# A Mamba and FFN block on one core: all four quarters of a tile's within-chunk products in one run, with new call orders and a new bank table

## The chip, the cores and the metric

One core of one Trainium2 chip runs the whole kernel. The metric is device time in microseconds (us). Engines: TensorE (PE; PEld is its weight load), VectorE (DVE), ScalarE (ACT), GpSimd (POOL), and SyncE (SP), which issues transfers.

## The reference

The input x is (2, 512, 256): two batches of 512 tokens. Cut to what matters:

```python
xn = layernorm(x)
z, xBC, dt = split(xn @ W_in.T)                 # 512, 768, 32 columns
xs, B, C = split(silu(causal_conv4(xBC)))       # 512, 128, 128 columns
dt = clip(softplus(dt + dt_bias), .001, .1)     # 32 heads of 16 columns
decay = exp(cs[l] - cs[s]) for l >= s           # cs: running sum of -dt * exp(A_log) in a chunk
y_intra = sum over s of (C[l].B[s]) * decay[l, s] * dt[s] * x[s]
state = state * exp(cs_last) + sum over s of exp(cs_last - cs[s]) * dt[s] * x[s] * B[s]
y = y_intra + exp(cs[l]) * C[l] . state_before + D * x
attn = rmsnorm(y * silu(z)) @ W_out.T
ffn = (silu(xn @ gate * gs) * (xn @ up * us)) @ down * ds
out = x + attn + ffn
```

## The kernel before

The tokens are cut into eight tiles of 128 (n = 0 to 7, four to a batch), each of two chunks of 64 (e = 0, 1). Weights and activations are split into a high and a low part (`w_hi`, `w_lo`, `xn_hi`, `xn_lo`), and a product takes three or two matmuls per piece of 128 rows.

Each engine runs a list of calls written out by hand, and each call waits on semaphores for what it reads and for the buffer that it writes. TensorE's list (from L815) has 222 calls, ScalarE's begins at L1171, VectorE's at L1628, GpSimd's at L464. Nothing reorders a list: a call that waits holds up all that stand behind it on its engine.

The calls of TensorE, with their lines: `turn_xn` (L592, transposes of xn), `dt_projection` (L613), `convolved(n, b)` and `gates(i, b)` (both L624, six matmuls of 512 columns: the x, B, C part and the z part of the input projection), `turn_dt`, `sums_of_da`, `cumulative_da` (running sums of dt * A), `gate_up(k)` and `down(k)` (L668, L682, the FFN, k = 0 to 23), `turn_tokens(n)` (L592) and `tokens_of_b(n)` (L592 and L707), `segments(n, q)` (L717, the exponents cs[l] - cs[s] for a quarter of the heads), `chunk_states(n)` (L729), `from_states(n)` (L741, C . state), `within_chunks(n, m)` (L753, quarter m of y_intra), `turn_inter(n)` (L762, adds the part from the states), `out_projection(n, half)` (L785, and L773 for the last tile), `sum_of_squares(n)` (L803) and `sum_of_last_squares()` (L796).

A tile's way after `segments(n, q)`: ScalarE `exp_segments(n, q)` (L1162, in place in the bank), VectorE `mix_tile(n, q)` (L1563), TensorE `within_chunks(n, q)`; with `turn_inter(n)` the bank "y" is full. Then VectorE `add_skip(n)` (L1601), GpSimd `gated(n)` (L438), ScalarE `y_high(n)` (L1097) and `squares(n)` (L1169), VectorE `y_low(n)` (L1577), GpSimd `sum_quarters` and `sum_halves`, TensorE `out_projection` and `sum_of_squares`, VectorE `mean_square(n)`, GpSimd `reciprocal_rms(n)` (L455), VectorE `result(n)` (L1625), GpSimd `add_ffn(n)` (L417), SP `store(n)`. The last tile has `gate_last(0)`, `gate_last(1)` (L1591, L1593, VectorE: an addition and a multiply for each half) in place of `add_skip` and `gated`, and its `result` comes after its `add_ffn`. An FFN piece k goes `gate_up`, ScalarE `gate` (L1133), VectorE `times_up_gate` (L1539) and `times_up` (L1547), ScalarE `fuse_high` (L1140), GpSimd `fuse_low` (L410), `down`; then VectorE `ffn_result` (L1610).

At the head VectorE takes the statistics (L1378, L1384), `variance_eps` (L1390), four `layer_norm` calls for batch 0 (L1399), `weights_low` (L1404, the low parts of three groups of weights after ScalarE's `weights_high`, L1039), `exponent_bits` and `magic_numbers` (L1412, L1417, the rounding of the FFN weights, which GpSimd finishes in `add_magic` and `take_magic`, L366, L371) and the convolution's `tap(b, n, k)` (L1450), whose first one is ScalarE's `last_tap(n, b)` (L1075). ScalarE also runs `w_out_normed` (L1083), `exp_dt` and `log_dt` (L1064, L1068), `silu_z` (L1124) and `silu_conv` (L1118).

The table `BANKS` says which results take each of the eight PSUM banks and in which order. A TensorE call that opens a bank waits for the reader of the bank's user before it:

```python
def claim(name, n=0):
    k, before, _ = JOB[name, n]
    if before:
        pe.wait_ge(*read_out(*before))
    return bank[k]
```

`read_out` (L255) names the reader: `mix_tile` for "seg", `times_up` for "gu", `exp_dt` for "dt", `cs_remainder` for "csT", the state's addition `next_state` for "s", `scale_inter` for "inter", the skip addition for "y" (for the last tile, the one of both halves).

One quarter of the products within chunks, called four times for a tile:

```python
def within_chunks(n, m):
    to = claim("y", n) if m == 0 else bank_of("y", n)
    if m == 0:
        pe.wait_ge(xdiag_ready, 4 * n + 4)
    pe.wait_ge(mix_ready, 4 * n + m + 1)
    for e in range(2):
        for i in range(GM):
            g = m * GM + i
            at = m * P + e * LC
            pe.matmul(to[32 * i:32 * (i + 1), at:at + LC], xdiag[:, n % 2, e, 32 * g:32 * (g + 1)],
                      mix[:, n % 2, g, e * LC:(e + 1) * LC],
                      start=(m == 0 and e == 0), stop=False, skip_group_check=True)
```

Each such matmul is two instructions in the profile, so a call is 16. Before, the list has two quarters, other calls, and two quarters for each tile.

Of the kernel before, what the change touches and what calls it, by code (L numbers as in the profile page):

```python
# [30 lines left out]
    [("xn_0", 0), ("conv_5", 0), ("btcb", 0), ("xtok", 0), ("gu", 3), ("gu", 6), ("z_0", 1), ("inter", 0),  # L31
     ("seg", 3), ("cs", 1), ("seg", 9), ("seg", 10), ("seg", 14), ("seg", 16), ("y", 3), ("gu", 20), ("out", 3),
     ("seg", 23), ("gu", 22), ("xtok", 7), ("seg", 31)],
    [("xn_1", 0), ("conv_4", 0), ("xn_0", 1), ("btcb", 1), ("gu", 0), ("conv_0", 1), ("conv_2", 1), ("gu", 9),
     ("s", 1), ("xtok", 2), ("seg", 4), ("inter", 1), ("xtok", 4), ("out", 0), ("out", 1), ("gu", 21), ("s", 11),
     ("s", 13), ("inter", 6), ("seg", 28), ("seg", 30), ("gu", 23)],
    [("dt", 0), ("z_0", 0), ("conv_2", 0), ("cs", 0), ("gu", 4), ("xtok", 1), ("conv_3", 1), ("gu", 13), ("gu", 15),
     ("seg", 6), ("csT", 1), ("seg", 8), ("z_3", 1), ("seg", 13), ("y", 2), ("inter", 3), ("seg", 18), ("seg", 20),
     ("s", 10), ("s", 12), ("seg", 25), ("y", 6), ("out", 5)],
    [("conv_0", 0), ("btcb", 2), ("s", 2), ("seg", 7), ("y", 1), ("seg", 11), ("btcb", 5), ("xtok", 5), ("seg", 19),  # L40
     ("gu", 17), ("gu", 19), ("inter", 4), ("xtok", 6), ("seg", 22), ("btcb", 7), ("seg", 24), ("seg", 26),
     ("out", 4), ("out", 6), ("squares", 7)],
    [("z_1", 0), ("dtok", 0), ("conv_5", 1), ("dt", 1), ("gu", 7), ("gu", 10), ("seg", 1), ("seg", 5), ("s", 3),
     ("btcb", 3), ("z_2", 1), ("seg", 12), ("s", 6), ("seg", 17), ("y", 4), ("y", 5), ("seg", 27), ("seg", 29),
# [26 lines left out]
def mamba_and_ffn_block(nc, x, w_bcdt, w_x, w_z, params, w_out_t, consts, seg_s, seg_l, gate_w, up_w, down_w, down_scale, out):  # L71
# [20 lines left out]
    with ExitStack() as ctx:  # L92
# [254 lines left out]
        def _(pool):  # L347
# [117 lines left out]
            reciprocal_std(0)  # L465
            add_magic(0, 0)
            take_magic(0, 0)
            add_magic(0, 1)
            add_magic(0, 2)
            take_magic(0, 1)  # L470
            take_magic(0, 2)
# [1466 lines left out]
```

## Time and profile before

| | |
|---|---|
| median of 3 runs | 154.72 us (154.71 to 156.14) |
| profiled execution | 154.87 us |
| its span | 153.1 us |
| TensorE busy | 139.4 us (91%), 1491 matmuls |
| VectorE busy | 128.3 us (84%), 247 instructions |
| ScalarE busy | 109.5 us (72%), 214 instructions |
| GpSimd busy | 106.5 us (70%), 119 instructions |

The span runs from the first to the last instruction of the program; the time has about 1.8 us more around it. Matmuls overlap, and their ends are modelled, so a single matmul's recorded length is more than what it adds to a run. In the chain that ended last each piece is listed with its start, its length and the engine and line that it ran on.

### The profile page before, as it was taken

What the parts mean: (1) busy time and instruction counts of PE and PEld (TensorE: products, weight loads), DVE (VectorE), ACT (ScalarE), POOL (GpSimd) and SP (SyncE); (2) the same over time, 40 slices, a digit from 0 to 9 for tenths busy, and PEclk for the clock granted to TensorE, in tenths of its full rate; (3) what the DMA queues carried; (4) which work ended last, traced back from release to release, by engine and by line L of the source; (5) the groups of instructions that cost most, each with busy time, mean ns of one, the idle gap of its engine ahead of it and who ended that gap; (6) DMA issues with size and microseconds to landing.
All of it is one profiled execution on the core that took longest, in us unless ns stands there. A gap on an engine that the chain in (4) does not pass through costs nothing.

```text
span 153.1 us, 4006 instructions
## 1 busy us (share of the span) xinstructions
PE 139.4 (91%) x1491; PEld 109.6 (72%) x1491; DVE 128.3 (84%) x247; ACT 109.5 (72%) x214; POOL 106.5 (70%) x119
## 2 busy tenths in 40 slices
PE   0496699969999999999999999999999999999990
PEld 0384487837888998868855876666997647877990
DVE  0887989999999985999989888799779788999761
ACT  3242979975799999999999889885952368873210
POOL 1207964993598856466387858785899689998863
PEclk9999999999999999999999999999999999999999
DMA  4999722100000100000000010000000004000022
GB/s 152 363 388 397 229 103 103 63 6 0 0 6 0 36 15 4 0 2 13 4 0 13 4 26 19 15 4 13 4 0 0 4 8 145 1 4 0 9 69 69
DMA packets 8115, 8.77 MB, mean 57 GB/s; under 512 B 3696, under 2 KB 6768, under 8 KB 8096
## 3 DMA queue, kind: packets, MB, share of 16 engines
q1 hardware_dynamic: 7536, 8.03, 15.7%
q10 hardware_dynamic: 560, 0.49, 1.0%
q8 instruction: 12, 0.20, 0.6%
q14 instruction: 7, 0.06, 0.1%
HBM read 7.27 MB, written 1.25 MB: 56 GB/s over the span
## 4 chain that ended last, share of the span: by engine, by line
PE 85%; DVE 4%; DMA 3%; issue 2%; ACT 2%; POOL 1%; POOLq 0%; ACTq 0%; DVEq 0%
PE bank L624 17%; PE bank L668 16%; PE bank L682 8%; PE bank L785 7%; PE bank L753 6%; PE bank L717 6%; PE bank L729 6%; PE bank L741 5%; PE bank L592 4%; DMA const<-in_consts 3%; PE bank L589 3%; PE bank L762 2%; DVE xbc L1450 2%; PE bank L707 1%; DVE xn_lo L1423 1%
## 5 line engine op out<-in xcount | busy, mean ns | idle before, releaser
L1450 DVE SCALAR_TENSOR_TENSOR xbc<-bank,par,xbc 128x511 f32<-128x511 f32 (+2 forms) x36 | 25.5, 739 | 1.0 <-ACT xbc L1075 0.7
L410 POOL TENSOR_TENSOR fuse_lo<-fuse,fuse_hi 128x256 fp32r<-128x256 f32 x24 | 17.9, 748 | 8.9 <-ACT fuse_hi L1140 8.9
L1162 ACT ACTIVATE bank<-bank 128x512 f32<-128x512 f32 x32 | 18.2, 585 | 6.3 <-PE bank L717 6.1
L1563 DVE TENSOR_TENSOR mix<-bank,btcb 128x512 f32<-128x512 f32 x32 | 21.3, 684 | 1.6 <-ACT bank L1162 1.3
L428 POOL TENSOR_TENSOR xn<-state,decay_all 128x512 f32<-128x512 f32 x12 | 13.0, 1087 | 6.2 <-DVE state L1512 3.2
L1156 ACT ACTIVATE xdiag<-xdt 64x256 f32<-64x256 f32 x32 | 13.3, 414 | 2.7 <-PE bank L762 2.1
L1133 ACT ACTIVATE fuse<-bank,half_gscale 128x256 f32<-128x256 f32 x24 | 11.1, 468 | 4.8 <-PE bank L668 3.4
L624 PE MATMUL bank<-xn_hi,w_hi 128*128 128x512 f32 x40 | 13.1, 408 | 1.3 <-issue 1.3
L1539 DVE SCALAR_TENSOR_TENSOR fuse<-fuse,bank 128x256 f32<-128x256 f32 x24 | 9.9, 414 | 4.7 <-ACT fuse L1133 4.5
L682 PE MATMUL bank<-down_q,fuse_hi 128*128 128x256 f32 x48 | 13.8, 311 | 0.0
L668 PE MATMUL bank<-xn_hi,gate_q 128*128 128x256 f32 x48 | 13.5, 304 | 0.0
L717 PE MATMUL bank<-at_l,at_s 76*128 76x128 bf16 x128 | 12.6, 221 | 0.0
L717 PEld LDWEIGHTS bank<-at_l,at_s 76*128 76x128 bf16 x128 | 7.9, 99 | 6.5 <-DVE mix L1563 1.6
L624 PE MATMUL bank<-xn_hi,w_lo 128*128 128x512 f32 x40 | 12.6, 394 | 0.0
L624 PE MATMUL bank<-xn_lo,w_hi 128*128 128x512 f32 x40 | 12.5, 395 | 0.0
L668 PE MATMUL bank<-xn_hi,up_q 128*128 128x256 f32 x48 | 12.5, 282 | 0.0
L668 PE MATMUL bank<-xn_lo,up_q 128*128 128x256 f32 x48 | 12.5, 282 | 0.0
L668 PE MATMUL bank<-xn_lo,gate_q 128*128 128x256 f32 x48 | 12.5, 282 | 0.0
L682 PE MATMUL bank<-down_q,fuse_lo 128*128 128x256 f32 x48 | 12.4, 280 | 0.0
L1547 DVE SCALAR_TENSOR_TENSOR fuse<-bank,guscale,fuse 128x256 f32<-128x256 f32 x24 | 11.5, 480 | 0.5
L438 POOL TENSOR_TENSOR sz<-skipped,sz 128x512 f32<-128x512 f32 x7 | 9.9, 1413 | 2.6 <-DVE skipped L1601 2.4
L1075 ACT ACTIVATE xbc<-bank,par 128x512 f32<-128x512 f32 x12 | 9.3, 775 | 3.2 <-PE bank L624 3.0
(149 smaller groups left out, 424.4 us busy)
## 6 DMA issues: line engine op xcount, KB each, us to landing
out<-x_sb SPq DMA_DIRECT2D x8, 128.0 KB, 1.8
x_sb<-in_x SPq DMA_DIRECT2D x3, 256.0 KB, 8.0
xbc<-in_gate_w SPq DMA_DIRECT2D x1, 768.0 KB, 7.8
xbc<-in_up_w SPq DMA_DIRECT2D x1, 768.0 KB, 9.7
sz<-in_down_w SPq DMA_DIRECT2D x1, 768.0 KB, 12.6
at_s<-in_seg_s SPq DMA_DIRECT2D x2, 304.0 KB
at_l<-in_seg_l SPq DMA_DIRECT2D x2, 304.0 KB
mix<-in_w_x SPq DMA_DIRECT2D x1, 512.0 KB, 6.2
```

What stands on the lines that cost most here:

```text
L410: pool.tensor_tensor(fuse_lo[:, k % 3, :], fuse[:, k % 3, :], fuse_hi[:, k % 3, :].bitcast(F32), ALU.subtract).then_inc(lo_ready, 1)
L428: pool.tensor_tensor(decayed[:, c % 2, :].rearrange("p (h q) -> p h q", q=HP), state[:, c % 3, :].rearrange("p (h q) -> p h q", q=HP), by_ ...
L624: last = pe.matmul(to[:, :], w[:, k, col:col + P], a[:, b, k, :], start=(n == 0), stop=(n == len(products) - 1))
L668: last = pe.matmul(to[:, at:at + SH], q[:, kt, i * P:(i + 1) * P], part[:, b, kt, half * SH:(half + 1) * SH], start=(n == 0), stop=(n == 2 ...
L682: last = pe.matmul(to[:, t * DIM:(t + 1) * DIM], part[:, k % 3, t * P:(t + 1) * P], down_q[:, i, :], start=(i == 0 and t == 0 and part is ...
L717: last = pe.matmul(to[:, i * P:(i + 1) * P], at_s[n % 2][:, GM * q + i, :], at_l[n % 2][:, GM * q + i, :], start=True, stop=True)
L1133: act.activation(fuse[:, k % 3, :], src[:, 0:SH], ACT.Tanh, scale=half_gscale[:, i:i + 1]).then_inc(gate_ready, 1)
L1156: act.activation(pick(xdiag[j * LC:(j + 1) * LC, n % 2, e, :])[:, :, j, :], pick(xdt[e * LC:(e + 1) * LC, n % 2, :])[:, :, j, :], ACT.Copy ...
L1162: act.activation(src[:, :], src[:, :], ACT.Exp).then_inc(seg_exp, 1)
L1450: dve.scalar_tensor_tensor(out=xbc[:, b, i, k:S], in0=src[:, 0:S - k], scalar=convw[:, i, TAPS - 1 - k:TAPS - k], in1=xbc[:, b, i, k:S], o ...
L1547: dve.scalar_tensor_tensor(out=fuse[:, k % 3, :], in0=bank_of("gu", k)[:, SH:2 * SH], scalar=guscale[:, k % NI:k % NI + 1], in1=fuse[:, k ...
L1563: dve.tensor_tensor(mix[:, n % 2, GM * q:GM * (q + 1), :], bank_of("seg", 4 * n + q)[:, :].rearrange("p (g t) -> p g t", g=GM), cb.unsquee ...
```

## The change

The four `within_chunks` calls of a tile stand in one loop for all eight tiles, so that 64 matmuls follow one another where there were 32 and 32. The lists of all four computing engines and the table `BANKS` are written anew around this; no function is changed, and each list holds the same calls as before. SP's list is the same. Cut to the parts that the text speaks of:

```diff
 BANKS = [
-    [("xn_0", 0), ("conv_5", 0), ("btcb", 0), ("xtok", 0), ("gu", 3), ("gu", 6), ("z_0", 1), ("inter", 0),
...
+    [("xn_0", 0), ("dt", 0), ("z_0", 0), ("conv_1", 0), ("csT", 0), ("conv_1", 1), ("gu", 8), ("gu", 11), ("gu", 13),
...
+     ("inter", 1), ("btcb", 4), ("out", 1), ("xtok", 6), ("seg", 22), ("btcb", 7), ("seg", 26), ("s", 14)],
...
         GpSimd
...
             reciprocal_rms(6)
+            reciprocal_rms(7)
             add_ffn(6)
             add_ffn(7)
-            reciprocal_rms(7)
...
         TensorE
...
-            within_chunks(0, 0)
-            within_chunks(0, 1)
-            gate_up(14)
-            within_chunks(0, 2)
-            within_chunks(0, 3)
+            for i in range(4):
+                within_chunks(0, i)
             gate_up(15)
...
             tokens_of_b(3)
-            within_chunks(1, 0)
-            within_chunks(1, 1)
             tokens_of_b(4)
-            within_chunks(1, 2)
-            within_chunks(1, 3)
             segments(2, 0)
+            for i in range(4):
+                within_chunks(1, i)
+            segments(2, 1)
             turn_inter(1)
...
+            for i in range(4):
+                within_chunks(5, i)
+            segments(6, 1)
             turn_inter(5)
-            segments(6, 1)
-            down(17)
-            gate_up(22)
+            segments(6, 2)
             from_states(6)
-            segments(6, 2)
-            within_chunks(6, 0)
-            within_chunks(6, 1)
             segments(6, 3)
             down(18)
             segments(7, 0)
             down(19)
-            turn_tokens(7)
             segments(7, 1)
-            within_chunks(6, 2)
-            within_chunks(6, 3)
-            segments(7, 2)
-            turn_inter(6)
-            segments(7, 3)
             out_projection(4, 0)
             out_projection(4, 1)
+            segments(7, 2)
+            sum_of_squares(4)
             chunk_states(7)
-            sum_of_squares(4)
+            for i in range(4):
+                within_chunks(6, i)
+            segments(7, 3)
+            turn_inter(6)
+            from_states(7)
             out_projection(5, 0)
             out_projection(5, 1)
-            from_states(7)
-            within_chunks(7, 0)
-            within_chunks(7, 1)
+            for i in range(4):
+                within_chunks(7, i)
             sum_of_squares(5)
+            turn_inter(7)
             gate_up(23)
             down(20)
-            within_chunks(7, 2)
-            within_chunks(7, 3)
             down(21)
-            turn_inter(7)
             out_projection(6, 0)
             out_projection(6, 1)
+            sum_of_last_squares()
+            sum_of_squares(6)
             down(22)
-            sum_of_squares(6)
+            down(23)
             out_projection(7, 0)
-            down(23)
             out_projection(7, 1)
-            sum_of_last_squares()
...
         ScalarE
...
             weights_high("z", 0)
             weights_high("z", 1)
+            w_out_normed(0)
+            w_out_normed(1)
             last_tap(0, 0)
-            w_out_normed(0)
+            w_out_normed(2)
             exp_dt(0)
+            w_out_normed(3)
             log_dt(0)
+            silu_z(0, 0)
             last_tap(1, 0)
-            for i in range(1, 4):
-                w_out_normed(i)
+            silu_z(1, 0)
             last_tap(2, 0)
-            silu_z(0, 0)
             last_tap(3, 0)
...
         VectorE
...
             token_stats(0, 3)
+            weights_low("bcdt", 0)
             mean_and_variance(0, 2)
+            weights_low("bcdt", 1)
             mean_and_variance(0, 3)
             variance_eps(0)
-            weights_low("bcdt", 0)
-            weights_low("bcdt", 1)
+            weights_low("x", 0)
+            half_scales()
             layer_norm(0)
+            weights_low("x", 1)
             layer_norm(1)
-            half_scales()
+            exponent_bits(0)
             layer_norm(2)
+            magic_numbers(0)
+            layer_norm(3)
             both_scales()
-            layer_norm(3)
-            weights_low("x", 0)
-            exponent_bits(0)
-            weights_low("x", 1)
-            magic_numbers(0)
-            minus_a()
+            token_stats(1, 0)
             xn_low(0, 0)
+            token_stats(1, 1)
             xn_low(0, 1)
-            token_stats(1, 0)
-            token_stats(1, 1)
+            token_stats(1, 2)
             weights_low("z", 0)
             weights_low("z", 1)
...
+            gate_last(0)
+            gate_last(1)
             times_up_gate(23)
-            result(4)
             times_up(23)
             result(5)
-            gate_last(0)
-            gate_last(1)
             mean_square(6)
+            mean_square(7)
             result(6)
             ffn_result(6)
             ffn_result(7)
-            mean_square(7)
             result(7)
```

The lines that name an engine only say whose list follows. At the end of ScalarE's list `fuse_high(23)` stands before `squares(7)`, as before.

## Rows read from the trace of the kernel before

**Rows 1.** Busy time in one stretch: length, then PE, PEld, DVE, ACT, POOL, PEclk, DMA.
```profile
60.00:106.00 46.00, 46.00 (x595) 33.49 (x597) 40.92 (x76) 42.20 (x83) 30.67 (x34) 1.00 0.04 9
```

**Rows 2.** The chain that ended last, its head: start, length, engine and line.
```profile
18.73 10.29 PE bank L624 x42
...
46.64 1.01 PE bank L613 x32
```

**Rows 3.** VectorE's instructions in order of time, the head: start, length, line, tiles.
```profile
7.14 0.73 DVE L1399 TENSOR_SCALAR xn<-x_sb,meanvar,rstd 128x256 f32<-128x256 f32 x2 [0.19 <-POOL rstd L351]
...
8.65 0.41 DVE L1399 TENSOR_SCALAR xn<-x_sb,meanvar,rstd 128x256 f32<-128x256 f32 x1
8.97 0.68 DVE L1404 TENSOR_TENSOR w_lo<-mix,w_hi 128x512 fp32r<-128x512 f32 x1
10.00 0.96 DVE L1412 TENSOR_SCALAR state<-xbc 128x1536 uint32<-128x1536 uint32 x1 [0.35 <-DMA xbc<-in_gate_w]
...
15.38 3.25 DVE L1404 TENSOR_TENSOR w_lo<-mix,w_hi 128x512 fp32r<-128x512 f32 x2 [1.03 <-ACT w_hi L1039]
```

**Rows 4.** The chain that ended last, its last pieces.
```profile
147.49 0.48 PE bank L682 x4
...
148.00 0.43 DVE ffn L1610
...
148.50 1.41 POOL x_sb L417 x2
149.91 0.54 POOLq L92
```

**Rows 5.** The chain, two segments calls of four matmuls.
```profile
86.34 0.23 PE bank L717 x4
...
97.80 0.33 PE bank L717 x4
```

**Rows 6.** TensorE's instructions in order of time, the head.
```profile
6.06 4.02 PE L589 MATMUL bank<-const 128*128 128x256 bf16 x18 [6.06 <-DMA const<-in_consts]
...
11.18 0.71 PE L589 MATMUL bank<-const 128*128 128x256 bf16 x5
...
16.76 0.64 PE L624 MATMUL bank<-xn_lo,w_hi 128*128 128x512 f32 x2
```

**Rows 7.** ScalarE's instructions in order of time, the head.
```profile
8.00 1.15 ACT L1039 ACTIVATE w_hi<-mix 128x512 fp32r<-128x512 f32 x2 [1.57 <-DMA mix<-in_w_x]
...
17.11 0.36 ACT L1064 ACTIVATE dtA<-bank,par 128x128 f32<-128x128 f32 x1
17.48 1.28 ACT L1068 ACT_TABLE_LOAD   x1
```

**Rows 8.** Groups by line and shape: count, busy us, mean ns of one, idle before.
```profile
L1563 DVE TENSOR_TENSOR mix<-bank,btcb 128x512 f32<-128x512 f32 x32 | 21.3, 684 | 1.6 <-ACT bank L1162 1.3
L1162 ACT ACTIVATE bank<-bank 128x512 f32<-128x512 f32 x32 | 18.2, 585 | 6.3 <-PE bank L717 6.1
...
L1547 DVE SCALAR_TENSOR_TENSOR fuse<-bank,guscale,fuse 128x256 f32<-128x256 f32 x24 | 11.5, 480 | 0.5
...
L753 PE MATMUL bank<-mix,xdiag 128*32 128x64 f32 x512 | 10.5, 222 | 0.0
...
L1539 DVE SCALAR_TENSOR_TENSOR fuse<-fuse,bank 128x256 f32<-128x256 f32 x24 | 9.9, 414 | 4.7 <-ACT fuse L1133 4.5
L438 POOL TENSOR_TENSOR sz<-skipped,sz 128x512 f32<-128x512 f32 x7 | 9.9, 1413 | 2.6 <-DVE skipped L1601 2.4
L1140 ACT ACTIVATE fuse_hi<-fuse 128x256 fp32r<-128x256 f32 x24 | 9.8, 413 | 2.1 <-DVE fuse L1547 1.8
...
L1169 ACT ACTIVATE square<-sz 128x512 f32<-128x512 f32 x8 | 5.0, 626 | 2.3 <-DVE sz L1593 2.2
...
L1601 DVE TENSOR_TENSOR skipped<-bank,skipped 128x512 f32<-128x512 f32 x7 | 4.8, 688 | 1.9 <-PE bank L762 1.9
...
L1097 ACT ACTIVATE xn_hi<-sz 128x512 fp32r<-128x512 f32 x7 | 4.4, 622 | 1.1 <-POOL sz L438 1.1
```

More of the change, by code:

```diff
@@ L858, in _ @@
             down(1)
+            down(2)
             gate_up(9)
-            down(2)
+            down(3)
             turn_tokens(1)
-            down(3)
-            segments(0, 0)
             down(4)
+            gates(0, 1)
             convolved(5, 1)
             down(5)
-            gates(0, 1)
             gate_up(10)
@@ L915, in _ @@
             segments(2, 3)
-            turn_tokens(3)
+            from_states(2)
             segments(3, 0)
-            turn_tokens(4)
-            segments(3, 1)
-            from_states(2)
             out_projection(0, 0)
             out_projection(0, 1)
+            segments(3, 1)
+            sum_of_squares(0)
             segments(3, 2)
-            tokens_of_b(5)
-            sum_of_squares(0)
-            segments(3, 3)
-            chunk_states(3)
-            within_chunks(2, 0)
@@ L940, in _ @@
-            within_chunks(3, 1)
-            segments(4, 2)
-            within_chunks(3, 2)
-            within_chunks(3, 3)
-            segments(4, 3)
-            chunk_states(4)
-            segments(5, 0)
-            within_chunks(4, 0)
-            within_chunks(4, 1)
-            turn_inter(3)
-            down(12)
-            gate_up(17)
-            down(13)
+            segments(4, 1)
+            for i in range(4):
+                within_chunks(3, i)
+            segments(4, 2)
+            down(12)
@@ L953, in _ @@
+            segments(4, 3)
+            turn_inter(3)
+            segments(5, 0)
+            sum_of_squares(1)
+            down(13)
+            gate_up(17)
+            chunk_states(4)
+            turn_tokens(5)
+            down(14)
             gate_up(18)
-            sum_of_squares(1)
-            down(14)
+            out_projection(2, 0)
+            out_projection(2, 1)
             gate_up(19)
@@ L1341, in _ @@
             spread_x(6, 1, 0)
+            spread_x(6, 1, 1)
+            y_high(4)
             exp_segments(5, 3)
-            spread_x(6, 1, 1)
+            fuse_high(20)
+            squares(4)
+            gate(22)
             b_tokens(7)
@@ L1364, in _ @@
             spread_x(7, 1, 1)
+            fuse_high(21)
+            y_high(5)
+            squares(5)
+            exp_segments(6, 2)
+            exp_segments(6, 3)
+            for i in range(3):
+                exp_segments(7, i)
+            fuse_high(22)
+            exp_segments(7, 3)
             y_high(6)
@@ L1668, in _ @@
             tap(0, 1, 1)
+            tap(0, 0, 2)
+            tap(0, 2, 1)
             tap(0, 2, 2)
             tap(0, 1, 2)
-            magic_numbers(1)
-            tap(0, 0, 2)
+            tap(0, 0, 3)
             tap(0, 3, 1)
@@ L1712, in _ @@
             times_up_gate(3)
+            tap(1, 3, 1)
+            tap(1, 3, 2)
             times_up(3)
-            for i in range(1, 4):
-                tap(1, 3, i)
-            for i in range(1, 4):
-                tap(1, 4, i)
+            tap(1, 4, 1)
+            tap(1, 3, 3)
+            tap(1, 4, 2)
             times_up_gate(4)
+            times_up_gate(5)
             times_up(4)
-            times_up_gate(5)
+            tap(1, 4, 3)
             times_up(5)
```

481 lines of the change are left out of this document (232 added, 249 removed), and 9 rows, old and new, of the table BANKS.

## The prediction

> **What bounds the kernel now.** Read first the busy time by stretch [rows 1]: between 60 and 106 us TensorE is busy for all 46.00 us, VectorE for 40.92 and ScalarE for 42.20. TensorE sets the time, and two engines run close behind it. The chain that ended last says where this is not so [rows 2]: it is TensorE nearly without a break from 18.73 us on, and ahead of that stands a hole. The second input projection ends at 17.40 [rows 6] and the first z projection, gates(0,0), starts at 18.73. VectorE's list shows what ended this wait [rows 3]: the two weights_low("z") subtractions fill 15.38 to 18.63 (3.25 us for two; one of the same shape took 0.68 earlier, with GpSimd idle). At the end the chain leaves TensorE after down(23) [rows 4] and runs over ffn_result, two GpSimd additions, a GpSimd power and the last result(7). So three things can move the time: work on TensorE, the head before about 46 us, and the order of the last few us.
>
> Times below are of the profiled execution, 154.87 us for a span of 153.1. The median of the runs shown, 154.72, is 0.15 lower; I take that off at the end. About 1% (1.55 us) is what a measurement can tell from no change.
>
> **The change, part by part.**
>
> (a) The array form. No instruction is added or removed: both TensorE lists hold the same 222 calls. Four kinds do not use the whole 128x128 array: within_chunks (128x32), from_states and the second part of tokens_of_b (128x64), chunk_states (64x128). A segments call of four matmuls takes 0.33 us in the chain behind a run of within_chunks and 0.23 behind a call of the full form [rows 5], so a change of form costs 0.10 us. Counted along the two lists from gate_up(0) on, the form changes 72 times before and 61 times after: each of the eight tiles loses one break in its within_chunks, and new neighbours save some changes (tokens_of_b(3) then (4)) and cost others. 11 x 0.10 = 1.1 us less on TensorE, all of it on the path. The ends are 0 and 2.4 us (11 times the 0.222 us with which one 128x32 matmul is recorded [rows 8]); I take 1.0, since the segments rows are of just such changes.
>
> The Trainium skill, "TensorEngine Tiling (Array Packing)", Key Properties, says that a change of tiling mode drains TensorE. By a drain as long as one recorded matmul the gain would be the 2.4 us. The segments rows give less than half of that, and the measurement decides here.
>
> (b) The head. VectorE now does weights_low("bcdt") before variance_eps(0), and puts weights_low("x") and the two 1536-wide exponent passes between the four layer_norm calls. Before, these began at 7.14 us, the last pair in time for TensorE, whose warm-up matmuls end near 10 [rows 3, 6]. After: weights_low("x",0) needs ScalarE's first half of w_hi for x, which ends at 8.6 (two take 1.15 from 8.00 [rows 7]); then 0.68 for it, 0.1 for half_scales, a layer_norm (0.36), weights_low("x",1) (0.6), a layer_norm, exponent_bits(0) (0.9), a layer_norm, magic_numbers(0) (0.9), and the fourth layer_norm ends near 13.1 instead of 9.1 [rows 3]. TensorE's transposes, the two xn_high copies, the two xn_low and the dt projection follow, so the first projection starts near 16.4 instead of 14.3: 2.1 us late. More than half of this falls into the hole at 17.4: weights_low("z") now starts near 16.1, again beside GpSimd's additions, and by the same 3.25 us ends at 19.35. gates(0,0) also claims the bank that exp_dt(0) reads; ScalarE reaches that behind last_tap(0,0) and w_out_normed(2), near 19.3, against 17.11 [rows 7], and ends it near 19.6. So gates(0,0) starts near 19.65, 0.9 us late.
>
> ScalarE's new order then puts log_dt and silu_z(0,0), with a table load of 1.28 us each [rows 7], ahead of last_tap(1,0), which comes near 23.5. VectorE waits for it about 0.8 us, and once more near 29 for last_tap(4,0). Walking down its list I reach the last tap of batch 0 about 1.1 us later than now. TensorE has slack there (its transposes and tokens_of_b(0) wait for VectorE's taps now too), and is asked for tokens_of_b(0) only 0.2 us later. What remains late is cs_remainder(0): it stands three taps behind times_up(0), and convolved(3,1) claims the bank that it reads: about 0.4 us of TensorE. I have dt_projection(1) start at 47.3 instead of 46.6 [rows 2]: +0.75. The ends are 0 (all of it hidden) and +2.1 (nothing hidden).
>
> (c) The middle. The new claims that I followed (gate_up(20) behind times_up(18), from_states(3) behind next_state(6), out_projection(3) behind scale_inter(4)) come out within 0.2 us of being ready. One does not. chunk_states(7) now takes its bank behind segments(6,2), so it waits for mix_tile(6,2). Its chain starts when turn_inter(5) ends: add_skip 0.69, gated 1.41, y_high 0.62, squares 0.63, exp_segments 0.59, mix_tile 0.68 [rows 8], 4.6 us, with six hand-overs near 5.0. TensorE has about 5.2 us of calls between the two. But add_skip(5) stands behind mix_tile(6,0), and gated(5) behind decayed_state(13) and add_ffn(3): 0.5 to 1 us more. That is a stall of about 0.5, with ends 0 and 1.5; queued behind it is all that is left of tiles 6 and 7.
>
> (d) The end. sum_of_last_squares moves in front of down(22) and down(23). It needs squares(7). out_projection(6) claims the bank that is free after the last half's addition; from that addition to the end of squares(7) stand the last multiply (0.5, an estimate: it has half a mix_tile's columns, and reads beside GpSimd), times_up_gate 0.41, times_up 0.48, fuse_high 0.41, squares 0.63 [rows 8], 2.4 us. TensorE has two halves of out_projection(6) meanwhile, about 1.5 us: it stalls 0.9. down(22), down(23) and out_projection(7) are queued behind, and all of them wait. On the other side reciprocal_rms(7) now stands before add_ffn(6) on GpSimd, which takes its 0.54 us off the chain down(23), ffn_result, two additions, result(7) [rows 4]. In TensorE's work down(23) keeps its place: the eight narrow matmuls go ahead of it and the first half of out_projection(7) behind. Sum: +0.9 - 0.55 = +0.35, with ends -0.55 (no stall) and +1.0. The bank table costs nothing by itself; its claims are those of (b) to (d). SP's list of transfers is unchanged, and each of its waits is on something that comes within 1 us of where it does now.
>
> Sum: -1.0 + 0.75 + 0.5 + 0.35 = +0.6 us on 154.87, that is 155.47, and 155.3 against the median.
>
> **The rivals.**
>
> Slower, by TensorE's clock. The first 18 warm-up matmuls take 0.22 us each for 256 columns (4.02 in all), the 1.2 GHz level; five later ones take 0.71 together, the 2.4 GHz level [rows 6]. The engine had worked without a pause before the clock rose, though the profile writes a granted 1.00 for every stretch. After the change TensorE has three transposes between 9.9 and 13.1. If the clock falls in that hole, the first projection takes 2.8 us instead of 1.4, and last_tap(0,0), exp_dt(0) and gates(0,0) all follow about 1.3 us later: 155.3 + 1.3 = 156.6. Against it: now the engine also pauses from 17.40 to 18.73 [rows 2, 6] and keeps its clock. It is decided by whether the first projection still runs at the high level. The Trainium skill, "TensorE: Matmul & The Clock Gate", Part 1, says that an idle engine goes back to half rate; no run so far shows whether this hole is enough.
>
> Slower, by waits without slack. ScalarE has 3.8 of 46 us free in the middle [rows 1]; if eight of the close claims of (c) each slip by 0.2 us, that is 1.6 us: 156.9.
>
> Faster: the head is hidden and the end does not stall. Then -1.0 to -1.5 in (a), 0 in (b) and (c), -0.55 in (d): 152.7 to 153.2. For it: TensorE has no stall now from 60 to 106 us [rows 1], so an order of this sort is met on the chip. Against it: the late layer_norm is read off rows of the same instructions.
>
> No gain by the longer runs: the 0.10 us belongs to the neighbours and comes back elsewhere; (a) is 0 and the time 156.3.
>
> **How the numbers follow.** Forecast 155.3 with 0.50; clock 0.14; slack 0.14; faster 0.17; no gain 0.05. The range 153.0 to 156.9 takes in all but the outer parts of these. More than 1% faster (under 153.2) is most of the faster rival: 0.15. More than 1% slower (over 156.3) is nearly all of clock and slack and half of no gain: 0.28. Within 1%: 0.57.
>
> **What would show it.** Right: the fourth layer_norm near 13 us, the first projection near 16.4, gates(0,0) near 19.6 at the high clock; eight unbroken runs of 64 within_chunks matmuls; a wait of about 0.9 us before sum_of_last_squares; result(7) directly after the second addition. Wrong: a fourth layer_norm before 11 us, a first projection of 2.8 us, or holes of a microsecond in TensorE between 50 and 140.

## The result, and the profile after

The kernel after takes 156.88 us (median of 12 runs, 155.84 to 159.20), the kernel before beside it 155.19 us (12 runs, 154.62 to 156.14). The ratio is 1.0094 with a 95% interval of 1.0056 to 1.0131: slower by just under 1%. (The ratio of a comparison leaves out runs that stand over 1.5% above the fastest of their kernel, so it does not follow from two medians.) The forecast was 155.3 in a range of 153.0 to 156.9. The profiled execution took 156.82 us for a span of 154.9, against 154.87 for 153.1 before: 1.8 us more span, where the sum had said 0.6.

The runs of one kernel differ by TensorE's mean granted clock, which is listed with each. Of 63 runs of the kernel before in three comparisons, 25 have 0.993 or more and a median of 154.79; of the 38 others, 29 lie between 0.98 and 0.993 with a median of 156.05. So where single kernels are compared below, the median of the runs at 0.993 or more stands beside the ratio.

Line numbers of after are 17 lower than before on VectorE and ScalarE, 3 on TensorE and one on GpSimd.

**The head.** VectorE's instructions of after in order of time, from the second layer_norm on, where [rows 3] had four layer_norms between 7.14 and 9.06:

```profile
10.28 0.41 DVE L1382 TENSOR_SCALAR xn<-x_sb,meanvar,rstd 128x256 f32<-128x256 f32 x1
10.61 0.95 DVE L1395 TENSOR_SCALAR state<-xbc 128x1536 uint32<-128x1536 uint32 x1
11.47 0.41 DVE L1382 TENSOR_SCALAR xn<-x_sb,meanvar,rstd 128x256 f32<-128x256 f32 x1
11.80 0.95 DVE L1400 TENSOR_SCALAR state<-state 128x1536 f32<-128x1536 f32 x1
12.66 0.41 DVE L1382 TENSOR_SCALAR xn<-x_sb,meanvar,rstd 128x256 f32<-128x256 f32 x1
```

The fourth layer_norm ends at 13.07; the forecast was 13.1. TensorE's transposes wait for these, and its clock falls. Busy time by stretch of after (length, then PE, PEld, DVE, ACT, POOL, granted clock, DMA):

```profile
9.00:13.00 4.00, 1.58 (x6) 0.53 (x4) 4.00 (x10) 0.26 (x2) 0.17 (x1) 1.00 1.05 397
13.00:17.00 4.00, 3.87 (x43) 2.79 (x43) 4.00 (x8) 3.14 (x6) 3.84 (x4) 0.57 1.03 370
17.00:20.00 3.00, 3.00 (x16) 2.16 (x12) 2.96 (x5) 1.31 (x3) 3.00 (x2) 1.00 0.44 146
```

TensorE has 1.58 us of work in the four before 13, and after that a granted clock of 0.57 on average, that is mostly 1.2 GHz. The first projection starts at 16.99 (forecast 16.4), and most of it runs at the high level. The lines of after are the start of that projection on TensorE and the ScalarE instruction that gates(0,0) then waits for:

```profile
16.99 0.73 PE L621 MATMUL bank<-xn_hi,w_hi 128*128 128x512 f32 x2
...
19.76 0.35 ACT L1047 ACTIVATE dtA<-bank,par 128x128 f32<-128x128 f32 x1
```

exp_dt(0), the dtA line, ends at 20.11 and frees the bank; gates(0,0) starts at 20.17, 1.44 us later than in [rows 2] (forecast 0.9).

**The middle.** TensorE's waits between 35 us and the end, first in the kernel before, then after (what it waited for, us in total, times, longest):

```profile
PE bank L592 <- DVE xbc L1450: 0.2, 1, 0.2
```

```profile
PE bank L589 <- DVE mix L1546: 0.8, 1, 0.8
PE bank L665 <- DVE xbc L1433: 0.5, 1, 0.5
PE bank L793 <- ACT square L1152: 0.4, 1, 0.4
PE bank L726 <- issue: 0.3, 1, 0.3
PE bank L714 <- ACT sz L1107: 0.2, 1, 0.2
```

From 0.2 us to 2.2. The order of time says which calls they are:

```profile
54.88 0.39 PE L665 MATMUL bank<-xn_hi,gate_q 128*128 128x256 f32 x1 [0.50 <-DVE xbc L1433]
...
85.05 0.33 PE L589 MATMUL bank<-const,xbc 128*128 128x128 f32 x1 [0.75 <-DVE mix L1546]
```

The first is gate_up(8): the new table puts it behind conv_1 of batch 1, so it waits for tap(1,3,3). The second is tokens_of_b(3): it now stands behind segments(1,2) in its bank and waits for mix_tile(1,2). The sum_of_last_squares wait is the third line, forecast at 0.9. chunk_states(7), for which 0.5 was forecast, starts at 136.71 with no wait at all. The stretch of [rows 1] reads:

```profile
60.00:106.00 46.00, 44.90 (x575) 33.88 (x574) 38.65 (x73) 41.07 (x83) 30.76 (x35) 1.00 0.05 11
```

TensorE is busy for 44.90 of 46 us, where it was 46.00. The runs themselves are there; the chain of after has them whole, between two segments calls that answer to [rows 5]:

```profile
86.41 0.33 PE bank L714 x4
86.73 1.03 PE bank L750 x64
87.77 0.33 PE bank L714 x4
```

Four within_chunks take 1.03 us together. Two took 0.59 before (72.82 to 73.41), so twice that is 1.18.

**The end.** The chain of after, its last pieces, against [rows 4]:

```profile
147.83 1.02 PE bank L793 x8
...
149.37 0.55 POOL rrms L454
...
150.34 0.42 DVE ffn L1593
...
150.83 0.73 POOL x_sb L416
151.56 0.69 POOLq L91
...
152.33 0.48 DVE x_sb L1608
```

The last power is off the end, as forecast: result(7) starts when the second addition is done. ffn_result starts 2.34 us later than before (150.34 and 148.00), result(7) 1.86 later (152.33 and 150.47).

**Where the 1.8 us came from.** At calls up to which both lists have issued the same set, TensorE's start after minus before gives its lateness: 0.85 at dt_projection(1) (47.42 and 46.57), 0.86 still at down(0), 1.45 behind it, 1.17 at turn_inter(0), 1.11 behind sums_of_da(1), 2.03 at tokens_of_b(3), 1.85 behind turn_inter(6), 1.49 at out_projection(6,0)'s end, 2.06 at the call behind out_projection(6). Head, two waits and the end's wait add up to 0.85 + 0.60 + 0.92 + 0.57 = 2.94. Between them TensorE wins back 0.34, 0.18 and 0.36, 0.88 in all, net of two further waits of after (0.2 and 0.3 in the list above). That is near the 1.0 of the form term, but the other new orders have a part in it too. The last 0.2 are won over the last few us, where the power is off the chain.

### The profile page after: what moved, and what is told of

The parts are those of the page before. It is cut to its first block, busy times and chain, and to the rows that moved or that the text cites. A ratio compares the mean times of both kernels' runs of the same rounds, so it can differ in the third digit from the quotient of the medians.

```text
span 154.9 us, 4004 instructions
## 1 busy us (share of the span) xinstructions
PE 140.1 (90%) x1491; PEld 109.8 (71%) x1491; DVE 127.2 (82%) x247; ACT 108.6 (70%) x214; POOL 107.0 (69%) x119
## 4 chain that ended last, share of the span: by engine, by line
PE 42%; POOL 14%; issue 12%; DVE 12%; ACT 12%; DMA 4%; POOLq 1%; SPq 1%; ACTq 1%; DVEq 0%
PE bank L621 9%; PE bank L665 7%; DMA mix<-in_w_x 4%; PE bank L782 4%; POOL fuse_lo L409 4%; PE bank L589 4%; POOL sz L437 3%; DVE xbc L1433 3%; PE bank L714 3%; PE bank L750 3%; PE bank L738 3%; PE bank L679 3%; POOL xn L427 2%; PE bank L726 2%; ACT xbc L1058 2%
## 5 line engine op out<-in xcount | busy, mean ns | idle before, releaser
L409 POOL TENSOR_TENSOR fuse_lo<-fuse,fuse_hi 128x256 fp32r<-128x256 f32 x24 | 17.6, 737 | 13.1 <-ACT fuse_hi L1123 13.1
L679 PE MATMUL bank<-down_q,fuse_hi 128*128 128x256 f32 x48 | 13.3, 302 | 0.0
L1123 ACT ACTIVATE fuse_hi<-fuse 128x256 fp32r<-128x256 f32 x24 | 9.8, 412 | 2.2 <-DVE fuse L1530 1.5
L401 POOL TENSOR_TENSOR xw<-xdt,decay_out 128x512 f32<-128x512 f32 x8 | 8.5, 1062 | 3.3 <-DVE xdt L1476 2.3
```

The costliest lines, as they stand in the source:

```text
L409: pool.tensor_tensor(fuse_lo[:, k % 3, :], fuse[:, k % 3, :], fuse_hi[:, k % 3, :].bitcast(F32), ALU.subtract).then_inc(lo_ready, 1)
L679: last = pe.matmul(to[:, t * DIM:(t + 1) * DIM], part[:, k % 3, t * P:(t + 1) * P], down_q[:, i, :], start=(i == 0 and t == 0 and part is ...
```

## The experiments

All numbers beside a ratio are medians. A "-" line is taken out, a "+" line put in.

**1. The runs of four alone, in the kernel before.** (e1_before_merged)

```
@@ TensorE, the same for each of the eight tiles
-            within_chunks(0, 0)
-            within_chunks(0, 1)
             gate_up(14)
-            within_chunks(0, 2)
-            within_chunks(0, 3)
+            for i in range(4):
+                within_chunks(0, i)
```

> The kernel before, with nothing changed but this: in TensorE's list the first two within_chunks of each tile stand directly in front of the last two. It has 60 changes of array form from gate_up(0) on, against 72 before. Theory A (the form changes cost 0.10 us each and all lie on the path): 12 x 0.10 = 1.2 us less, so a ratio to the kernel before of 0.992, and one run of four within_chunks takes 1.03 us instead of 2 x 0.59. Rival B (the gain is taken up by the next wait, because VectorE and ScalarE run close behind): TensorE's busy sum falls as well, but the time stays within 0.3 us, ratio 0.998 to 1.002. Rival C (a form change is only attributed to the neighbour): the recorded calls around get longer and TensorE's busy sum stays.

Measured: ratio 1.0063 [1.0022, 1.0105], 156.45 us; at a clock of 0.993 or more 155.75 against 154.79. Neither of the three: slower by 1.0 us. TensorE's waits from 35 us on in this kernel:

```profile
PE bank L592 <- DVE state L1496: 0.6, 1, 0.6
PE bank L592 <- DVE fuse L1531: 0.3, 1, 0.3
PE bank L717 <- DVE inter L1508: 0.3, 1, 0.3
PE bank L668 <- DVE fuse L1531: 0.2, 1, 0.2
PE bank L592 <- DVE xbc L1434: 0.2, 1, 0.2
PE bank L717 <- DVE mix L1547: 0.2, 1, 0.2
```

1.8 us of waits, 1.6 more than before (the xbc line is before's own). In order of time they are gate_up(14) 0.24, tokens_of_b(4) 0.59, segments(4,0) 0.15, segments(4,2) 0.31, chunk_states(6) 0.13 and turn_tokens(7) 0.31: all six are calls that stood between the two halves of a tile. The first halves were work that TensorE did while a bank came free. From the first run of four to the end TensorE's lateness against before grows by 1.11 us (1.34 to 2.45), although the list has twelve changes of form fewer: the runs uncovered more than they saved. The 1.34 ahead of them come of TensorE's clock, taken up in experiment 8.

**2. VectorE's old head, in the kernel after.** (e2_after_old_head)

```
-            weights_low("bcdt", 0)
             mean_and_variance(0, 2)
-            weights_low("bcdt", 1)
             mean_and_variance(0, 3)
             variance_eps(0)
-            weights_low("x", 0)
-            half_scales()
+            weights_low("bcdt", 0)
+            weights_low("bcdt", 1)
             layer_norm(0)
-            weights_low("x", 1)
             layer_norm(1)
-            exponent_bits(0)
+            half_scales()
             layer_norm(2)
-            magic_numbers(0)
-            layer_norm(3)
             both_scales()
+            layer_norm(3)
+            weights_low("x", 0)
+            exponent_bits(0)
+            weights_low("x", 1)
+            magic_numbers(0)
```

> The kernel after, with VectorE's first 15 steps after token_stats(0,3) in the order of before (the four layer_norms in one run, weights_low('x') and the exponent passes of matrix 0 behind them). Theory A (the head is worth what it shows): the fourth layer_norm ends near 9.1, the granted clock stays at 1.00 in 10:14 and 14:20, the first projection starts near 14.4, gates(0,0) near 19.0 instead of 20.17, dt_projection(1) 0.6 to 0.9 earlier than 47.42, and the time falls by 0.6 to 0.9 us: ratio to the kernel before near 1.004. Rival B (the waits behind it, at gate_up(8) and tokens_of_b(3), hang on VectorE's and ScalarE's own chains): dt_projection(1) is earlier, but the time falls by less than 0.3.

Measured: ratio 0.9995 [0.9958, 1.0032], 155.12 us. Nearly all that the change costs is gone with these 15 lines. Theory A holds, and its size was too small: about 1.5 us (0.9995 for 1.0094, two comparisons). TensorE in this kernel:

```profile
18.75 0.70 PE L621 MATMUL bank<-xn_hi,w_hi 128*128 128x512 f32 x2 [0.75 <-ACT dtA L1047]
```

gates(0,0) is back at 18.75, and TensorE is 1.48 us earlier than in after behind dt_projection(1) (46.95 and 48.43). That is also 0.6 earlier than before (47.58): the change's other orders gain 0.6 us between 20 and 47, and the new head had hidden this.

**3. The same 15 lines alone, put into the kernel before** (the diff of experiment 2, the other way round).

> The kernel before with one part of the change alone: VectorE's 15 steps behind token_stats(0,3) in the order of after, so that weights_low('x') and the exponent passes stand between the layer_norms. Theory A (this alone makes the head late, whatever the banks and the other orders): the fourth layer_norm ends near 13.1, the granted clock falls between 13 and 17 us, gates(0,0) starts near 20 instead of 18.73, and the time is 1.0 to 1.6 us above the kernel before, ratio 1.007 to 1.010. Rival B (in the order of before there is slack behind the head, and the price comes from the new bank claims and ScalarE's new order): gates(0,0) is within 0.5 us of 18.73 or TensorE is on time again at dt_projection(1), ratio below 1.003.

Measured: ratio 1.0140 [1.0091, 1.0189], 157.67 us; at a clock of 0.993 or more 157.38, 2.6 above before. TensorE starts gates(0,0) at 20.99, 2.26 late, and stays 2.5 late to the last call. Theory A holds, and again the price was above what was expected. The head of the kernel before has no slack for a late layer_norm. Not all of the 2.6 us is the order, though: in this execution TensorE's matmuls were recorded as long as at 1.2 GHz until the first projection (last section), and gates(0,0) starts 0.82 later than the 20.17 of after, whose clock was up again by then. So about 0.8 of the 2.6 is, as an estimate from these two starts, the clock's.

**4. The clock held through the late head, in the kernel after.**

```
-            for i in range(4):
-                turn_xn(0, 0, i)
+            turn_xn(0, 0, 0)
+            for i, count in ((1, 4), (2, 7), (3, 7)):
+                warm_up(count, bank[7])
+                turn_xn(0, 0, i)
```

> The kernel after, with TensorE's hole between its first four transposes filled: 4, 7 and 7 warm-up matmuls stand in front of turn_xn(0,0,1), (0,0,2) and (0,0,3); nothing else is changed. Theory A (the late head costs by TensorE's clock as well as by its lateness): the granted clock stays at 1.00 from 10 to 20 us, the first projection starts near 16.2 instead of 16.99, gates(0,0) near 19.3 instead of 20.17, and the time is 0.5 to 0.9 us below the kernel after, ratio to the kernel before about 1.005. Rival B (gates(0,0) is held by weights_low('z') and exp_dt(0) anyway): the clock stays up, gates(0,0) starts within 0.2 of 20.17 and the time is that of the kernel after, 1.009. Rival C (the fillers do not hold the clock): rows as in the kernel after, and the fillers delay the transposes.

Measured: ratio 1.0116 [1.0063, 1.0168], 156.92 us, no better than the kernel after. Busy time by stretch:

```profile
9.00:13.00 4.00, 3.17 (x25) 2.05 (x22) 4.00 (x9) 0.42 (x2) 0.01 (x1) 1.00 1.06 399
13.00:17.00 4.00, 2.86 (x45) 1.87 (x44) 4.00 (x8) 3.03 (x6) 3.88 (x3) 1.00 1.04 372
```

The clock stays at 1.00, and gates(0,0) starts at 20.05 instead of 20.17. TensorE in the same kernel, the dt projection:

```profile
15.37 0.65 PE L610 MATMUL bank<-xn_hi,mix 128*32 128x128 f32 x16 [0.77 <-DVE xn_lo L1408]
```

It waits 0.77 us for the copies of the transposed tiles, and exp_dt(0) follows behind that. Rival B holds against the execution of after that was profiled: there the late layer_norm sets the time, and the slow clock lay beside it. It does not hold for every execution. In that of experiment 5, whose head is the same as in after, TensorE is at the low level into the first projection:

```profile
17.32 1.22 PE L621 MATMUL bank<-xn_hi,w_hi 128*128 128x512 f32 x2
```

Its first two matmuls take 1.22 us where after has 0.73, and gates(0,0) starts at 21.05, 0.88 later than in after. So in a late head the clock costs nothing or 0.9 us, by when it is up again.

**5. The two late banks served earlier, in the kernel after.**

```
@@ VectorE
-            tap(1, 4, 1)
             tap(1, 3, 3)
+            tap(1, 4, 1)
@@ VectorE
-            next_state(3)
             mix_tile(1, 2)
+            next_state(3)
@@ ScalarE
+            exp_segments(1, 2)
             y_high(0)
             squares(0)
-            exp_segments(1, 2)
```

> The kernel after, with the two chains shortened that free the banks of gate_up(8) and tokens_of_b(3): VectorE does tap(1,3,3) ahead of tap(1,4,1), and mix_tile(1,2) ahead of next_state(3); ScalarE does exp_segments(1,2) ahead of y_high(0) and squares(0). Theory A (the two new claims cost what the trace shows in front of them, 0.50 and 0.75 to 0.9 us): gate_up(8) follows down(0) without a wait, tokens_of_b(3) follows cumulative_da(1) without a wait, and gate_up(16) starts near 86.9 instead of 88.29; time 1.2 us below the kernel after, ratio to the kernel before near 1.001. Rival B (VectorE and ScalarE are themselves late there, and TensorE meets the next of their results sooner): the two waits are gone, others of 0.2 to 0.5 us stand behind them, and the time falls by less than 0.5.

Measured: ratio 1.0108 [1.0050, 1.0165], not to be told from the kernel after. The trace tells more: both waits are gone, and between gate_up(7) and gate_up(16) TensorE's lateness against after falls from 2.13 to 1.21 us, by 0.92. The 2.13 itself is TensorE's clock, which was low twice in this execution, in the head and from 35 to 39 us. The 0.92 is the second wait alone. At gate_up(8) the lateness falls to 1.46, but it is back at 1.89 at segments(0,0) and at 2.18 at cumulative_da(1), which now has a wait of its own for next_state(3), the call that was moved back:

```profile
PE bank L631 <- DVE state L1495: 0.2, 1, 0.2
```

At tokens_of_b(3) it falls to 1.26. So A holds for the second wait, and rival B for the first, whose gain comes back as waits behind it. The effect on the time is not shown here; experiment 7 has it without that disturbance.

**6. The old end, in the kernel after.**

```
@@ TensorE
-            sum_of_last_squares()
-            sum_of_squares(6)
             down(22)
-            down(23)
+            sum_of_squares(6)
             out_projection(7, 0)
+            down(23)
             out_projection(7, 1)
+            sum_of_last_squares()
@@ GpSimd: reciprocal_rms(7) behind add_ffn(7); VectorE: mean_square(7) behind ffn_result(7)
```

> The kernel after, with the end in the order of before: sum_of_last_squares last on TensorE and mean_square(7) and reciprocal_rms(7) behind ffn_result(7) and the last addition. Theory A (the new end costs 0.2 to 0.35 us in all: 0.41 us of wait and what is queued behind it, less the 0.54 us power): time 0.2 to 0.35 us below the kernel after, ratio to the kernel before 1.007 to 1.008. Rival B (the wait before sum_of_last_squares is filled by nothing else, so the end is worth its whole 0.41 us and more): 0.6 us or more below the kernel after. Rival C (the power off the last chain is worth more than the wait): slower than the kernel after by 0.1 to 0.5.

Measured: ratio 1.0106 [1.0054, 1.0159]; a difference of 0.3 us is below what such runs resolve. In the profiles: TensorE was 0.30 us later than in after at down(20) (145.18 and 144.88), and both spans are 154.9. So the old end is shorter by 0.3 in these two profiles, as theory A and the forecast's term (d) have it.

**7. Experiments 2, 5 and 6 together.** (e5_after_all)

> The kernel after with three edits together: VectorE's old head, the two chains in front of gate_up(8) and tokens_of_b(3) shortened, and the old end. Theory A (head, middle and end add up, and the runs of four are then worth what they save): 1.5 (head) and 0.9 (the two chains: TensorE was 0.92 us less late at gate_up(16) than ahead of gate_up(8)) and 0.3 (end) below the kernel after. Among runs whose mean granted clock is at or above 0.995, 153.9 against 154.8 of the kernel before; ratio to the kernel before 0.994 to 0.996, since about a third of the runs fall to a lower mean clock in either kernel. Rival B (with the head gone the next waits take the place): ratio 0.999 to 1.002, as with the old head alone.

Measured: 154.16 us, ratio 0.9977 [0.9944, 1.0010]; at a clock of 0.993 or more 154.11 (9 of 12 runs) against 154.72 for the kernel before in this comparison. By the ratio it can't be told from before; by the undisturbed runs it is 0.6 us faster, and 1.0 below experiment 2's 155.08. Theory A was 0.2 us too hopeful.

**8. What divides the runs of the kernel before.** Experiment 1's profile has TensorE at the low clock in mid-kernel, while it is busy:

```profile
35.00:36.00 1.00, 1.00 (x11) 0.82 (x11) 1.00 (x3) 0.43 (x1) 0.90 (x1) 0.69 0.00 0
36.00:37.00 1.00, 1.00 (x7) 1.00 (x6) 1.00 (x5) 0.63 (x1) 0.00 (x0) 0.50 0.00 0
```

It lost 1.48 us against before there (36.54 to 37.93 became 37.37 to 39.41 for convolved(0,1)). Ahead of it lies the hole in front of tokens_of_b(0), which the kernel before has too. The stretches of before:

```profile
31.00:32.00 1.00, 0.66 (x4) 0.42 (x4) 1.00 (x3) 0.58 (x3) 1.00 (x2) 1.00 0.00 0
32.00:33.00 1.00, 0.27 (x3) 0.18 (x3) 1.00 (x2) 1.00 (x2) 0.92 (x2) 1.00 0.03 8
```

So the hole was filled, in the kernel before, by matmuls whose result is overwritten:

```
-            for i in range(4):
-                turn_xn(1, 1, i)
+            for i in range(3):
+                turn_xn(1, 1, i)
+            for _ in range(14):
+                pe.matmul(bank_of("xn_1", 1)[:, 3 * P:4 * P], tri[:, :], whole[:, 0, :], start=True, stop=True)
+            turn_xn(1, 1, 3)
```

> The kernel before, with 14 matmuls of 128 columns between turn_xn(1,1,2) and turn_xn(1,1,3), into columns that turn_xn(1,1,3) then overwrites; nothing else. They fill about 0.8 us of the stretch from 31.4 to 32.7 us in which TensorE waits for tokens_of_b(0). Theory A (the 1.2 us between the two groups of runs of the kernel before are a stretch at the low clock that follows this hole): all or nearly all runs have a mean granted clock of 0.995 or more and lie between 154.4 and 155.2, ratio to the kernel before 0.993 to 0.998. Rival B (the low stretch comes from the holes at 12 to 14 or at 17.4 to 18.7 us, or from outside): a third or more of the runs stay near 156 at a clock of 0.99 or less. Rival C: the fillers delay xn_high(1,1), and all runs are 0.3 us or more longer than 154.8.

Measured: all 12 runs between 154.37 and 154.94, all at 0.993 or more; ratio 0.9947 [0.9918, 0.9977]. In the kernel before beside it 6 of 23 runs were at that clock, with a median of 154.75, the same as the 154.75 here. The stretches with the fillers:

```profile
31.00:32.00 1.00, 1.00 (x18) 0.97 (x16) 1.00 (x2) 0.57 (x2) 1.00 (x2) 1.00 0.00 0
32.00:33.00 1.00, 0.81 (x13) 0.47 (x10) 1.00 (x3) 0.81 (x2) 0.92 (x2) 1.00 0.03 8
```

Theory A holds: 0.8 us of matmuls whose result nobody reads remove a loss of 1.2 us or more that came in over half of the runs. The Trainium skill, "TensorE: Matmul & The Clock Gate", Part 1, says that an idle TensorE goes back to half rate. Here it had not been idle for long: it was busy for 0.66, 0.29, 1.00 and 0.62 of the four us from 31 to 35 in experiment 1, and fell after that.

**9. The three edits and fillers.** (e7_all_and_fill) Experiment 7, with 16 warm-up matmuls instead of 5 ahead of the dt projection, 7 ahead of turn_xn(1,1,0) and 4 ahead of tokens_of_b(0).

> The three edits together as in e5_after_all, and fillers in TensorE's holes of the first 35 us: 16 warm-up matmuls instead of 5 ahead of the dt projection, 7 ahead of turn_xn(1,1,0) and 4 ahead of tokens_of_b(0). Theory A (the spread between the runs of one kernel, 1.2 us in the kernel before, is a stretch at the low clock that follows a hole): nearly all runs have a mean clock of 0.995 or more, the median is the time of the undisturbed runs, 153.9 to 154.2, and the ratio to the kernel before 0.992. Rival B (the clock falls by something else than the kernel's holes): a third or more of the runs stay at a mean clock of 0.99 or less and 1.2 us longer. Rival C (the fillers delay what stands behind them): all runs 0.3 to 1 us longer than those of e5_after_all.

Measured: 154.04 us (6 runs, 153.44 to 154.37, all at 0.994 or more); ratio 0.9899 [0.9854, 0.9945]. This is the fastest of all the kernels. Its 1% is against all runs of before, of which 10 of 17 were at a mean clock below 0.993 here (154.04 / 0.9899 is 155.6, between the two groups of before). Against the 7 others, 154.72, it is 0.7 us or 0.4%: that is the change with its head, its waits and its end mended, and nearly the same as in experiment 7 (154.11). The fillers add that no run falls to the low group.

**10. The runs of four split again, in the kernel of experiment 9.**

```
@@ TensorE, so in each of the eight tiles
-            for i in range(4):
-                within_chunks(0, i)
+            within_chunks(0, 0)
+            within_chunks(0, 1)
             gate_up(15)
+            within_chunks(0, 2)
+            within_chunks(0, 3)
```

> The kernel of e7_all_and_fill with the change itself undone where it costs nothing else: in each tile the call behind the run of four within_chunks (gate_up(15), segments(2,1), out_projection(1), segments(4,2), out_projection(3), segments(6,1), segments(7,3), sum_of_squares(5)) stands between the second and the third. That is 15 changes of array form more. Theory A (a change costs 0.10 us on the path once no wait covers it): 15 x 0.10 = 1.5 us above e7_all_and_fill, so about 155.5, ratio to the kernel before 0.998 or more. Rival B (the interposed call fills a wait, as in the kernel before with the runs merged, so that splitting costs nothing): within 0.4 us of e7_all_and_fill. Between the two: as many waits as are covered.

Measured: 156.92 us, all 12 runs at 0.994 or more; ratio 1.0066 [1.0035, 1.0098]. That is 2.9 us above experiment 9, twice theory A. In the profiles TensorE falls from 0.34 us ahead to 2.59 behind, 2.9 in all. Its waits from 35 us on, of which experiment 9 had only the one for sz (0.3) and one of 0.3 in front of chunk_states(5):

```profile
PE bank L714 <- DVE state L1513: 0.5, 1, 0.5
PE bank L782 <- DVE xn_lo L1578: 0.4, 1, 0.4
PE bank L782 <- DVE inter L1525: 0.3, 1, 0.3
PE bank L714 <- ACT sz L1125: 0.3, 1, 0.3
PE bank L714 <- ACT btcb L1148: 0.2, 1, 0.2
PE bank L631 <- DVE state L1513: 0.2, 1, 0.2
```

The new ones are segments(6,1), out_projection(1), out_projection(3) and segments(2,1), which now come half a run earlier than what they wait for: 1.4 us, less the 0.3 at chunk_states(5). (The last line, cumulative_da(1), adds 0.01 to the lateness.) The price of a change is read best where no wait is near: in tiles 0, 3, 6 and 7 TensorE loses 0.23, 0.26, 0.23 and 0.21 us against experiment 9, over two changes each, so 0.12 a change. 15 times that is 1.7; the rest of the 2.9 is the waits. So the price of a change is right, and what stood beside it in the sum, that the calls around the runs can be moved at no cost, is not.

All of it in one table (us; "held" is the runs at a clock of 0.993 or more). Kernels with the new head (after, 3, 5 and 6) are not sorted by it: the low clock from 13 to 17 us alone puts the mean of after at 0.989, and the low level in the head of experiment 3 leaves it at 0.997. The ratios stand on different mixes of before's runs: by the medians, those of 3, 4 and 9 on 155.1 to 155.6 and that of 7 on 154.5. So the held medians are what to compare for the rest.

| kernel | median | ratio to before | held: runs, median |
|---|---|---|---|
| after | 156.88 | 1.0094 | 1 of 12 |
| 1 before, runs of four | 156.45 | 1.0063 | 6 of 12, 155.75 |
| 2 after, old head | 155.12 | 0.9995 | 8 of 12, 155.08 |
| 3 before, new head | 157.67 | 1.0140 | 3 of 6, 157.38 |
| 4 after, clock held | 156.92 | 1.0116 | 4 of 6, 156.87 |
| 5 after, two banks | 156.93 | 1.0108 | 1 of 6 |
| 6 after, old end | 156.74 | 1.0106 | 1 of 6 |
| 7 after, 2 + 5 + 6 | 154.16 | 0.9977 | 9 of 12, 154.11 |
| 8 before, hole filled | 154.75 | 0.9947 | 12 of 12, 154.75 |
| 9 as 7, holes filled | 154.04 | 0.9899 | 6 of 6, 154.04 |
| 10 as 9, runs split | 156.92 | 1.0066 | 12 of 12, 156.92 |

## Why the prediction was right and wrong

The forecast, no difference above 1%, came out by a hair: 0.94%, with an interval across 1%, and 156.88 lies at the very end of the range. Against the undisturbed runs (154.79 before, 156.87 for experiment 4's kernel, which is after with the clock held) it would be 1.3%, so it was luck that the measured ratio stayed within 1%. The sum was 1.2 us short of the profiled spans' 1.8, and one term carries most of that: by lateness the terms are +0.85 (b), +1.52 (c), +0.37 (d) and -0.88 for (a), where the forecast had +0.75, +0.5, +0.35 and -1.0.

- **(a) The array form: right.** 0.10 us a change was read off two segments rows; experiment 10 gives 0.12 in the tiles without a wait, and in after TensorE won back 0.88 us, all orders together, where 1.0 was forecast. Counted strictly from gate_up(0) the lists have 68 and 59 changes, nine fewer; the 72 and 61 take in a few calls ahead of it.
- **(b) The head: right in each step, and too small as a price.** The fourth layer_norm (13.07 for 13.1), gates(0,0) (20.17 for 19.65, since the dt projection waited for the copies longer) and dt_projection(1) (0.85 late for 0.75) follow the steps. But the 0.85 was a net figure: 1.5 us of late head less 0.6 that the other new orders gained up to 47 us. Experiments 2 and 3 showed the 15 lines at 1.5 us in after and 2.6 in before, about 0.8 of the 2.6 by the clock (the estimate there). To undo them is worth all of it.
- **(c) The middle: the step that failed.** "The new claims that I followed come out within 0.2 us of being ready. One does not. chunk_states(7)". That one does not wait; gate_up(8) and tokens_of_b(3), which were not followed, cost 0.60 and 0.92 us in their place. Both are claims on a bank whose reader stands far down VectorE's list: behind tap(1,4,1), which itself waits for last_tap(4,1), and behind next_state(3) and a table load of 1.28 us. Experiments 5 and 7 took both waits away; in experiment 5 that won 0.92 of the 1.5, all of it at the second.
- **(d) The end: right in sum.** Forecast +0.35; the profile of after gives +0.37 (1.49 behind out_projection(6,0), 1.86 at result(7)), those of experiment 6 +0.3. The wait was shorter than forecast (0.41 listed, 0.57 in lateness, for 0.9), another 0.28 is lost between it and ffn_result, which the forecast had at nothing, and the power gives back 0.48 for 0.55. That the sum fits is in part chance.
- **The rivals.** The clock did fall in the head's hole. In the profiled execution of after it was up again for most of the first projection and cost nothing that can be seen (experiment 4); in the execution of experiment 5 it cost 0.9 us, where the rival had 1.3. "Waits without slack" gave 156.9 for eight small slips; the cause was two large ones. That its number is the measured one is chance, and its reason holds in part: the second wait went by a new order alone, while the gain at the first came back as other waits. That the gain of the longer runs comes back elsewhere was put at 0.05; experiment 1 shows that it does, with interest, when the runs are made without new orders around them.

## What to carry to other kernels

A call that interrupts a run may be there to fill a wait: before it is moved, look whether what stood behind it is ready by then, since the saving per change (0.10 to 0.12 us) is smaller than most uncovered claims (0.13 to 0.59 in experiment 1, 0.6 and 0.9 in after). Where a table hands one buffer from reader to next writer, follow every pair whose reader stands behind a wait on its own queue, not only the close ones at the end. A wait that is taken away has to be followed as well, since its gain can come back behind it (gate_up(8)). And where the times of one kernel fall into two groups, look for a hole in TensorE's first part and fill it before judging a change of 1%.

## What the hardware showed that was not expected

TensorE's clock falls while it is busy, some us after a hole that is short: in experiment 1 TensorE was busy for 0.66 and 0.29 us of the two from 31 to 33 (0.66 and 0.27 in the rows of before), for 1.00 from 33 to 34 and 0.62 from 34 to 35, fully busy from 35 on, and at 1.2 GHz for most of 35 to 39. Of the kernel before 38 of 63 runs lie below a mean of 0.993; the 29 from 0.98 up are 1.3 us longer than the others by their medians, the 9 below that 2.1. That it comes of this hole in them follows from experiment 8, where filling it leaves no such run in 12.

The profile's granted clock can't be read alone at the start of a program. In experiment 3's kernel it is written as 1.00, and TensorE's five warm-up matmuls of 256 columns still took as long as at 1.2 GHz:

```profile
14.42 1.27 PE L589 MATMUL bank<-const 128*128 128x256 bf16 x5
15.62 1.08 PE L613 MATMUL bank<-xn_hi,mix 128*32 128x128 f32 x16
```

The first line is 1.27 us for five where [rows 6] has 0.71; the projection behind it, 1.08, took 0.65 in experiment 4 at the high clock. TensorE was at the low level there, and this does not appear in the column. The same holds for the head of experiment 5, whose column is 1.00 from 9 to 35 us, and it is why a mean clock of 0.997 does not show a run without a loss.
